# One gate operation per tile on GpSimd, and the last batch's gate on VectorE, in the top-k stream of a four-layer transformer kernel

**Trace summary.** The page is one execution under the profiler, slowest core; times in us unless marked ns, Lnnn a source line. Parts: engine busy times, 40 slices in busy tenths (PEclk is TensorE's granted clock), DMA queues, the critical chain, the costliest instruction groups (busy, mean ns, idle before and its releaser), DMA issues.

```text
span 3621.6 us, 44752 instructions
## 1 busy us (share of the span) xinstructions
PE 3248.5 (90%) x16744; PEld 1639.6 (45%) x16744; DVE 1963.8 (54%) x4360; ACT 1560.4 (43%) x2634; POOL 615.7 (17%) x548
## 2 busy tenths in 40 slices
PE   7999898998899999799989899777779999999996
PEld 3344444333555555434444443355545544444444
DVE  3666454662112311356645466213448997988982
ACT  2555444553212211155544455313336676665662
POOL 2000000000000000000000000001014446464464
PEclk8999999998799999799999999878779999987898
DMA  2000000000200000100000000020000000000000
GB/s 96 6 7 1 1 1 7 1 1 6 107 1 6 6 0 9 77 1 7 7 1 1 7 1 1 28 80 1 1 7 7 1 7 1 7 1 7 1 1 12
DMA packets 11431, 46.76 MB, mean 13 GB/s; under 512 B 1376, under 2 KB 5728, under 8 KB 9568
## 3 DMA queue, kind: packets, MB, share of 16 engines
q1 hardware_dynamic: 10656, 42.00, 3.1%
q0 software_dynamic: 576, 2.10, 0.2%
HBM read 42.00 MB, written 2.10 MB: 12 GB/s over the span
## 4 chain that ended last, share of the span: by engine, by line
PE 73%; DVE 10%; ACT 7%; POOL 5%; issue 4%; DMA 1%; another core or an unknown queue 1%; SPq 0%; POOLq 0%; DVEq 0%; ACTq 0%
PE S L1288 14%; PE O L1302 7%; PE A L2021 6%; PE S L1815 4%; PE A L1265 3%; PE T L2031 3%; ACT pT L762 2%; PE T L1822 2%; PE O L1827 2%; PE S L1265 2%; PE T L1396 2%; PE T L1386 2%; PE T L1342 2%; PE A L1342 2%; POOL pn L623 2%
## 5 line engine op out<-in xcount | busy, mean ns | idle before, releaser
L762 ACT ACTIVATE pT<-S 128x512 f32<-128x512 f32 x1024 | 558.3, 596 | 832.8 <-PE S L1288 831.2
L2219 DVE TENSOR_REDUCE negmax<-S 128x1 f32<-128x512 f32 x512 | 353.2, 690 | 638.3 <-PE A L1265 514.3
L623 POOL TENSOR_TENSOR pn<-probs 128x512 f32<-128x512 f32 x256 | 324.7, 1272 | 397.0 <-ACT probs L1028 388.2
L1288 PE MATMUL S<-W 32*128 32x512 f32 x1024 | 338.1, 651 | 39.9 <-ACT pT L762 38.9
L1288 PE MATMUL S<-stk 32*128 32x512 f32 x1024 | 335.9, 643 | 31.7 <-ACT pT L762 30.6
L2219 DVE TENSOR_REDUCE negmax<-A 128x1 f32<-128x512 f32 x512 | 348.5, 681 | 2.8 <-PE A L1265 2.8
L1265 PE MATMUL S<-stk 32*128 32x512 f32 x512 | 299.0, 664 | 6.8 <-DVE negmax L2219 6.0
L1265 PE MATMUL A<-stk 32*128 32x512 f32 x512 | 300.7, 668 | 0.0
L1265 PE MATMUL S<-W 32*128 32x512 f32 x512 | 288.6, 643 | 0.6 <-DVE negmax L2219 0.5
L1265 PE MATMUL A<-W 32*128 32x512 f32 x512 | 288.8, 644 | 0.0
L1035 ACT ACTIVATE pT<-T 128x512 f32<-128x512 f32 x256 | 153.0, 598 | 155.5 <-PE T L1822 153.0
(11 more groups left out here) (390 smaller groups left out, 5851.3 us busy)
## 6 DMA issues: line engine op xcount, KB each, us to landing
W<-in_w SPq DMA_DIRECT2D x4, 2048.0 KB, 13.0
cx<-in_ctxT SPq DMA_DIRECT2D x12, 512.0 KB, 3.7
W<-in_w SPq DMA_DIRECT2D x1, 4358.0 KB, 14.5
W<-in_w SPq DMA_DIRECT2D x1, 3328.0 KB, 16.4
stk<-in_pw SPq DMA_DIRECT2D x2, 1536.0 KB, 6.5
W<-in_w SPq DMA_DIRECT2D x1, 3072.0 KB, 14.8
stk<-in_pw SPq DMA_DIRECT2D x1, 2304.0 KB, 9.3
x_all<-in_x SPq DMA_DIRECT2D x4, 512.0 KB, 14.0
```

The lines of the kernel that those rows point to most:

```text
L623: pool.tensor_tensor(pn[:, i % 3, :], probs[:, i % 2, :], probs2[:, i % 2, :], ALU.subtract).then_inc(pn_ready.handle, 1)
L762: act.activation(hT[:, i % 8, :], S[i % 2][:, :], ACT.Exp, scale=QSC).then_inc(exp_ready.handle, 1)
L1288: mm(S[i % 2][:, :], k[rows(r), g, t * P:(t + 1) * P], q[rows(r), g, :], start=True, stop=True).then_inc(second_psum.handle, 1)
L2219: dve.tensor_reduce(negmax[:, gg % 2, t, row:row + 1], F[i % 2][:, :], AX.X, ALU.max, negate=True).then_inc(max_ready.handle, 1)
```

**Timings so far.**

| what | us |
|---|---|
| median of 3 runs (3627.01 to 3631.43) | 3630.96 |
| the profiled execution's own time | 3623.45 |
| span of its trace | 3621.6 |
| TensorE busy (90% of the span) | 3248.5 |
| VectorE busy (54%) | 1963.8 |
| ScalarE busy (43%) | 1560.4 |
| GpSimd busy (17%) | 615.7 |

**Computes.**

```python
def _topk_cross_attn(h, ctx, w_q, b_q, w_kv, b_kv, w_co, b_co):
    ...
    scores = jnp.einsum('bqhd,bkhd->bhqk', q, k) / jnp.sqrt(jnp.float32(D)).astype(h.dtype)
    top_s, top_i = jax.lax.top_k(scores, TOPK)
    attn = jax.nn.softmax(top_s, axis=-1)
    ...

def _swiglu(h, w_m1, b_m1, w_m2, b_m2):
    u = h @ w_m1 + b_m1
    a, b = (u[..., :HID], u[..., HID:])
    return jax.nn.silu(a) * b @ w_m2 + b_m2
```

**Modification.** GpSimd's three gate operations are put into three functions, called in three successive tiles. ScalarE writes the tanh straight into `hid`, the other two gate buffers become three each, and the down projections and what follows them move two tiles on. For the last batch VectorE does the gate, in two operations.

```diff
-        ups = [BB[:, 0:2 * C], BB[:, 3 * C:5 * C]]
-        curve = W[:, 0:2 * U].rearrange("p (i n) -> p i n", i=2)
-        gate_in = W[:, 2 * U:4 * U].rearrange("p (i n) -> p i n", i=2)
+        ups = [BB[:, 0:2 * C], BB[:, 3 * C:5 * C], W[:, 3 * U:4 * U]]
+        gate_in = W[:, 0:3 * U].rearrange("p (i n) -> p i n", i=3)
...
                 def gated(f, j):
 
-                    e = curve[:, j % 2, :]
+                    e = hid[:, j, :]
                     pool.wait_ge(up_raw.handle, up_raw.at(L, f, j + 1))
                     pool.sem_inc(passed, 1)
                     step.did(pool.tensor_scalar(e, e, 1.0, None, ALU.add))
+
+                def curved(f, j):
+
+                    e = hid[:, j, :]
                     step.wait()
-                    step.did(pool.tensor_tensor(e, e, gate_in[:, j % 2, :], ALU.mult))
+                    step.did(pool.tensor_tensor(e, e, gate_in[:, j % 3, :], ALU.mult))
+
+                def multiplied(f, j):
+
                     step.wait()
-                    pool.tensor_tensor(hid[:, j, :], ups[j % 2], e, ALU.mult).then_inc(hid_ready.handle, 1)
+                    pool.tensor_tensor(hid[:, j, :], ups[j % 3], hid[:, j, :], ALU.mult).then_inc(hid_ready.handle, 1)
...
-                        if c == up_at(2 * j + 1) + 1 and p >= 1:
+                        if 1 <= p < B and c == up_at(2 * j + 1) + 1:
                             gated(p - 1, j)
-                    if c == 62 and p >= 1:
+                        if 1 <= p < B and c == up_at(2 * j + 1) + 2:
+                            curved(p - 1, j)
+                        if 1 <= p < B and c == up_at(2 * j + 1) + 3:
+                            multiplied(p - 1, j)
+                    if c == 63 and p >= 1:
...
                     if n % 2:
-                        act.activation(ups[j % 2], X[1][:, :], ACT.Identity, bias=SV[:, m1 + NH + j:m1 + NH + j + 1]).then_inc(up_raw.handle, 1)
+                        act.activation(ups[j % 3], X[1][:, :], ACT.Identity, bias=SV[:, m1 + NH + j:m1 + NH + j + 1]).then_inc(up_raw.handle, 1)
                         return
-                    if j >= 2:
-                        act.wait_ge(hid_ready.handle, hid_ready.at(L, f, j - 1))
-                    act.activation(curve[:, j % 2, :], X[0][:, :], ACT.Tanh, bias=hbias[:, j:j + 1], scale=0.5)
-                    act.activation(gate_in[:, j % 2, :], X[0][:, :], ACT.Identity, bias=hbias[:, j:j + 1], scale=0.5).then_inc(sil_ready.handle, 1)
+                    if j >= 3:
+                        act.wait_ge(hid_ready.handle, hid_ready.at(L, f, j - 2))
+                    act.activation(hid[:, j, :], X[0][:, :], ACT.Tanh, bias=hbias[:, j:j + 1], scale=0.5)
+                    act.activation(gate_in[:, j % 3, :], X[0][:, :], ACT.Identity, bias=hbias[:, j:j + 1], scale=0.5).then_inc(sil_ready.handle, 1)
...
-                        if 52 <= c < 60:
-                            down(p - 1, (c - 52) // 2, c % 2)
+                        if 54 <= c < 62:
+                            down(p - 1, (c - 54) // 2, (c - 54) % 2)
...
+                def last_gated(f, j):
+
+                    e = hid[:, j, :]
+                    dve.wait_ge(up_raw.handle, up_raw.at(L, f, j + 1))
+                    step.did(dve.scalar_tensor_tensor(out=e, in0=e, scalar=1.0, in1=gate_in[:, j % 3, :], op0=ALU.add, op1=ALU.mult))
+                    step.wait()
+                    dve.tensor_tensor(e, e, ups[j % 3], ALU.mult).then_inc(hid_ready.handle, 1)
...
+                        for j in range(NH):
+                            if p == B and c == up_at(2 * j + 1):
+                                last_gated(p - 1, j)
...
-                        if c in (55, 57, 59, 61):
-                            ffn_added(p - 1, (c - 55) // 2)
+                        if c in (57, 59, 61, 63):
+                            ffn_added(p - 1, (c - 57) // 2)
```

**After the run.** Faster: a run takes 1.0% less time than it did.

The changed kernel takes 3591.67 us (median of 4 runs, 3591.38 to 3595.22), beside 3630.85 us before: a ratio of 0.9897, 95% interval 0.9879 to 0.9914, or 31 to 44 us faster. The profiled execution is the 3595.22 us one (span 3593.4 us). The profiled execution of before was a quick one, 3623.45 us, so the two traces differ by less, 28.2 us. They also enter the stream at different times (first tile at 2696.8 us before, 2702.7 after), although nothing ahead of it was changed; from that tile to the end the traces differ by 34.0 us, and that is what has to be found.

What follows compares the result with a forecast made beforehand. The stream was taken as bound by a loop, not an engine: GpSimd's three gate operations in a row delay the next difference and ScalarE's exponential. Sum: 3631 - 17 - 2 - 8 = 3604 us, range 3594 to 3618.

Steps and rivals of the forecast that it cites:

- the gates in the stream: Up-projection tiles of three batches: one GpSimd operation behind each difference saves 0.24 us on 24 tiles each, about 17 us.
- the tail: Last batch's up projections, where nothing streams: gates every 3.43 us in place of 4.15, 8 us saved.
- The step that failed: Down projections in the stream: their later start costs nothing, an earlier release of them may give some 2 us.
- The way to slower: Stream loop: an operation behind every difference delays all 24, 3.5 us a tile, 14 us lost, ending at 3637 us; slower 0.03.

**Why the prediction was right in its direction and wrong in its sizes.**

The forecast was 3604 us, from 3594 to 3618: 17 us from the gates in the stream, 2 at the down projections, 8 in the tail. Measured were 3591.7 us, 39.2 us below the time before. The direction held; the sum was too small, and two of its three terms were far from what their stretches show. That it came within 12 us is in part luck: by the traces the gates were put some 12 us too high and the down projections some 15 too low.

**The main cause.** The largest part of the gain is at the down projections: 16.7 of the 34.0 us by which the two traces differ from the stream's first tile to the end (22.2 without the output projection that follows the last of them, which lost 5.6 us at a lower TensorE clock). Moving the down projections two tiles later, alone, shortened that stretch by 16.2 us (191.9 to 175.7 us over the three batches of the stream that carry a feed-forward). Before, TensorE stopped in its queue for the last gate at tile 52, and the scores and the transposes of the attention sums stood behind it: VectorE idled 7.63 us for scores and 3.37 us for the transposes in the first batch with gates. In the changed kernel it waits there 4.00 us for scores and not at all for the transposes. Dividing the attention sums two tiles later, with nothing else changed, brought 9.7 of the 16 us in its one trace, so the wait for the transposes may be a good part of it; how the gain divides between the transposes, the scores and TensorE's clock, which rose from 0.80 to 0.94 there, stays open.

**By device time the steps weigh differently.** The move alone took off 6.7 us (3628.8 to 3622.1). The whole change with GpSimd's three operations left in their old tile took 3612.3 us, and only with them out of it 3591.7: that step, some 20 us between two sessions, is the largest. The two accounts part in the tiles ahead of the gates and at the first gates (0 to 36 of a batch): against the kernel before, the move alone lost 6.7 us there, the change with the operations in their old tile 9.7, both at a low TensorE clock, while the whole change gained 2.4. So the gain at the down projections is shown by stretch, and it reaches the time in full only together with the other parts.

**The step that failed: the move of the down projections two tiles later, set at 2 us.** "The later start of the down projections costs nothing, as they wait for the same gates; an earlier release of them may give some 2 us." It was 16.7 us. The step priced the move only by the gate that the down projections wait for, and did not look at what stands behind them in TensorE's queue. The gate itself comes no earlier: TensorE waits 3.45 us for it after, 1.68 before. The wait moved to a place where less hangs on it. With two of the three gate operations left out, TensorE still waits 1.86 us, and tiles 51 to 63 of the three batches gave another 7.6 us: the last gate's lateness is still paid there.

**The gates in the stream: the right mechanism, 17 us forecast, 4.5 found in tiles 36 to 51.** It was argued that GpSimd's three operations in a row hold back the next difference and ScalarE's exponential behind it. ScalarE's wait for it, 10.0 us in 66, is indeed gone in the same stretch. The gain was taken as 0.24 us on each of 24 tiles. Both numbers were off. TensorE's need was set at 3.06 us a tile, from a stretch that ran two tiles past the last up projection; over tiles 36 to 51 alone it is busy 47.5 us in 15 tiles before, 3.17 each, and after the change these tiles take 3.18. With two gate operations left out they still take 3.18 (47.67 us), so GpSimd no longer sets their pace, and TensorE, busy 47.0 of these 47.67 us, does. And the first nine tiles with up projections lost nothing before in two batches of three: they took 23.8 us, 2.64 a tile, with VectorE busy throughout. The Trainium skill says in "Trainium Kernel Development and Optimization", section Performance Expectations, that matmul busy time is a bad measure of how close a kernel is to its roofline. No run here bears on the roofline; as a sign that TensorE sets the pace of a stretch, its busy time was a fair one at full clock, once the stretch was cut rightly: 47.0 busy in 47.67 us.

**One operation per tile is not what did it.** With the three operations put back into one tile, that of the first, the changed kernel took 3612.3 us, 20.6 more; one tile later 3588.8 us, nothing more. So the operations have to be out of that tile, in which TensorE has two pieces of the up projections, not apart. Of the 20.6 us, 12.1 are in tiles 0 to 36 at a lower TensorE clock, which the kernel with the operations one tile later did not have. In all four traces with the three operations in the old tile, tiles 0 to 36 took 336.5 to 348.1 us, in the four without 321.8 to 334.4. But in the trace of the kernel with the operations put back the slow matmuls of one batch came ahead of its first gate, and the kernel with only the division moved has the operations in the old tile and yet had three runs at 3611.4 to 3613.6 us. Whether their place brings the low clock about or only falls together with it was not settled.

**The tail: 8 us forecast, 10.6 in the traces, 11.7 with the last gate back on GpSimd (3603.4 us).** The mechanism held to the detail: 3.43 us a gate, VectorE's two passes 0.69 us each where 0.8 was estimated, three buffers without effect (the tail with them on GpSimd is 63.4 us, 61.7 before). To the first down projection the tail became 8.1 us shorter (39.6 to 31.5), as forecast. What was missing is the clock: that down projection took 6.12 us after an idle time of 7.36 us, 3.72 after 2.23 us, and 6.66 after 10.18 us. The Trainium skill says in "TensorE: Matmul & The Clock Gate", Part 1, that the gate goes by how busy the engine has lately been, and these two traces agree: from the first down projection to the end the granted clock was 0.81 before and 0.99 after. But the idle time just before is not all of it, and this part of the gain is in part luck: in the kernel without two of the gate operations the same projection took 5.41 us after the same 2.23 us.

```profile
3558.27 5.41 PE L1951 MATMUL T<-W,hid 128*128 128x256 f32 x16 [2.23 <-DVE hid L2634]
```

**The way to slower did not come.** One operation behind each difference was to delay all of them; the wait of the exponentials for them went to zero instead in the stretch of the gates.

**What remains.** The runs differ by some 5 us more than the traces do. The profiled execution of before, 3623.45 us, is quicker than every timed one (3627.0 to 3631.4), and that of after is the slowest of its four.

**What to carry to other kernels.**

When work in an in-order queue waits for another engine, ask what stands behind it: here, moving the waiting work past what others need gained more than making it ready earlier. Cut a stretch at the tiles that really hold the work before dividing busy time by a count, or the next limit comes out too low. A burst on a side engine need not be split; another place in the stream may do as well. And read a part's worth both by stretch and by time: here they differ, as a gain in one stretch was lost in another.

**What the runs showed that was not expected.**

TensorE's granted clock in tiles 0 to 27 of the last streamed batch, whose work is the same in all these kernels, lay between 0.57 and 0.79 on average (its two levels are 1.0, 2.4 GHz, and 0.5, 1.2 GHz), and the stretch took from 99.94 to 82.35 us, 93.30 in the changed kernel and 91.31 before. That is as much as a part of the change is worth. The kernel with only the division moved shows it within one kernel: three runs at 3611.4 to 3613.6 us with a mean clock of 0.921 to 0.923, one at 3628.28 us with 0.917. So 10 us and more can come or go in a stretch that an edit does not touch, even between runs of one kernel; what sets it is not shown. Parts of a change therefore need to be compared stretch by stretch.
